# The second norm's matrix work of one image moved behind the next image's second values, into banks of the score buffer

**Trace summary.** The page is one execution under the profiler, slowest core; times in us unless marked ns, Lnnn a source line. Parts: engine busy times, 40 slices in busy tenths (PEclk is TensorE's granted clock), DMA queues, the critical chain, the costliest instruction groups (busy, mean ns, idle before and its releaser), DMA issues.

```text
span 402.7 us, 7088 instructions
## 1 busy us (share of the span) xinstructions
PE 314.5 (78%) x2496; PEld 234.0 (58%) x2496; DVE 248.3 (62%) x940; ACT 134.6 (33%) x368; POOL 117.0 (29%) x146
## 2 busy tenths in 40 slices
PE   3698796996987969969969975547999989407663
PEld 3584585784875857857858754434555544206552
DVE  3747327669668688698695687864555545105764
ACT  4320231331462463443613625430444434300000
POOL 5210103103202221131031033007777777720000
PEclk9999597796896996987977969655999999856998
DMA  6940699999401401413223000005699994149992
GB/s 165 337 167 3 174 330 291 261 359 253 156 25 54 158 33 41 160 57 104 71 72 132 28 33 2 33 33 110 162 271 268 267 273 123 50 191 421 402 390 81
DMA packets 52708, 65.83 MB, mean 163 GB/s; under 512 B 4446, under 2 KB 47568, under 8 KB 52672
## 3 DMA queue, kind: packets, MB, share of 16 engines
q1 hardware_dynamic: 34224, 42.66, 35.0%
q10 hardware_dynamic: 15376, 15.47, 11.0%
q0 software_dynamic: 3072, 7.25, 7.2%
HBM read 46.03 MB, written 21.53 MB: 168 GB/s over the span
## 4 chain that ended last, share of the span: by engine, by line
PE 41%; issue 25%; DMA 11%; DVE 10%; POOL 6%; ACT 4%; SPq 1%; POOLq 0%; DVEq 0%
DMA egu<-y_dram 5%; PE ps_a L1194 5%; PE ps_s L1438 4%; PE ps_o L1293 4%; PE ps_b L1310 4%; PE ps_c L1322 3%; DMA scm<-h_dram,tok_ix 3%; PE ps_o L1289 3%; POOL y_dram L485 3%; PE ps_b L1331 2%; PE ps_o L1246 2%; DMA decay<-h_dram,tok_ix 2%; DVE egu L1098 2%; PE ps_a L1301 2%; POOL rstd L421 2%
## 5 line engine op out<-in xcount | busy, mean ns | idle before, releaser
L421 POOL TENSOR_TENSOR rstd<-ve,half_exp 128x2 f32<-128x2 f32 x15 | 11.1, 737 | 141.6 <-DVE ve L677 141.6
L844 DVE TENSOR_TENSOR scm<-ps_s,decay 128x2048 f32<-128x2048 f32 x16 | 36.6, 2286 | 16.5 <-PE ps_s L1272 16.5
L1464 PE MATMUL ps_a<-egu,ident 128*128 128x256 f32 x48 | 13.8, 446 | 22.9 <-DVE egu L1098 22.9
L1098 DVE TENSOR_TENSOR egu<-egu 128x1536 f32<-128x1536 f32 x8 | 14.0, 1756 | 25.9 <-DMA egu<-y_dram 25.9
L549 ACT ACTIVATE h_both<-rise,place 128x128 bf16<-128x128 f32 x91 | 27.5, 402 | 6.0 <-DVE place L951 6.0
L1438 PE MATMUL ps_s<-egu,x 128*64 128x192 f32 x256 | 29.4, 351 | 0.0
L1293 PE MATMUL ps_o<-scm,v_eo 128*32 128x128 f32 x512 | 25.8, 347 | 1.0
L1464 PEld LDWEIGHTS ps_a<-egu,ident 128*128 128x128 f32 x48 | 10.5, 226 | 26.2 <-issue 18.5
L1310 PE MATMUL ps_b<-gate_sb,h2T 128*128 128x64 f32 x64 | 15.1, 414 | 8.9 <-ACT h2T L571 8.9
L1076 DVE SCALAR_TENSOR_TENSOR z<-z,ps_s 128x96 f32<-128x96 f32 x32 | 8.1, 254 | 22.3 <-ACT z L635 22.2
L1194 PE MATMUL ps_a<-h_both,w_qkv 128*128 128x256 f32 x64 | 19.3, 454 | 2.8 <-ACT h_both L529 2.8
(11 more groups left out here) (259 smaller groups left out, 761.2 us busy)
## 6 DMA issues: line engine op xcount, KB each, us to landing
y_dram<-y_zeros ACTq DMA_DIRECT2D x8, 1536.0 KB, 5.9
egu<-y_dram SPq DMA_DIRECT2D x16, 768.0 KB, 10.0
egu<-in_L_ffn_w_gate SPq DMA_DIRECT2D x16, 384.0 KB, 9.9
egu<-in_L_ffn_w_up SPq DMA_DIRECT2D x16, 384.0 KB, 10.7
ed<-in_L_ffn_w_down SPq DMA_DIRECT2D x16, 384.0 KB, 12.0
mod_b<-mod_dram SPq DMA_DIRECT2D x8, 384.0 KB, 3.8
h_dram<-h2row SPq DMA_DIRECT2D x8, 320.0 KB, 2.3
pre<-in_L_attn_x SPq DMA_DIRECT2D x8, 256.0 KB, 6.1
```

What stands on the lines that cost most here:

```text
L421: g.tensor_tensor(out_, in_, half_exp[:, which], ALU.pow).then_inc(S[done], 1)
L844: v.tensor_tensor(scm[:].rearrange("p r j q t -> p (r j q t)"), ps_s[:].rearrange("p r n -> p (r n)"), decay[:].rearrange("p r j q t -> p ...
L1098: v.tensor_tensor(y[:, :, 0:3], y[:, :, 0:3], y[:, :, 3:6], ALU.add).then_inc(S["y_half"], 1)
L1464: last = mm.matmul(ysum[b % 2][:, C * i:C * i + C], ident[:], y[:, i, j], start=(j == 0), stop=(j == 2))
```

**Timings so far.**

| | us |
|---|---|
| median of 3 runs (lowest, highest) | 404.2 (401.7, 404.49) |
| the profiled execution | 404.41 |
| its span | 402.7 |
| PE busy | 314.5 |
| DVE busy | 248.3 |
| ACT busy | 134.6 |
| POOL busy | 117.0 |
| mean granted share of the TensorE clock | 0.853 |

**Task.**

```python
mod = (silu(c) @ wmod).reshape(8, 6, 1, 256)      # sa, ca, ga, sb, cb, gb for each image
h = layernorm(x) * (1 + ca) + sa
x = x + ga * attention(h)                          # the x2 below
h = layernorm(x) * (1 + cb) + sb                   # the second norm, h2 below
x = x + gb * (routed_experts(h) + shared_expert(h))

# attention: 16 heads of 16, two chunks of 128 tokens for each image
#   scores = q @ k.T * decay mask;  o = scale * (scores @ v + (q * lam) @ state)
#   state carries the first chunk into the second;  rmsnorm twice, then the projection
# routed_experts: logits = h @ gate_w; sigmoid; best 4 of 8 groups; best 6 of 64 experts;
#   every expert takes at most 48 of an image's tokens: silu(h @ w_gate) * (h @ w_up) @ w_down
# shared_expert: silu(h @ ws_gate) * (h @ ws_up) @ ws_down
```

**Change tried.** Five things, all in the loop or its tail:

1. `norm2_transpose(s - 1)` and `logits(s - 1)` leave their place ahead of `values(s, 1)`; with `gate_up(s - 1)` they stand behind `values(s, 1)` and `norm1_transpose(s + 1)`. They write banks 0, 1 and 2 of `ps_s` in place of `ps_a`, `ps_b` and `ps_c`. `scores(s + 1, 0)` now waits for their readers.
2. `shared_down(s - 2)` moves ahead of `values(s, 1)`; `out_stats(s)` moves from the next step's start to a place between the transposes and the logits.
3. On DVE, `residual` is cut in two: `residual_scaled` stays ahead of `mask(s, 1)`; the sum with x, the statistics, and both `norm_apply` stand behind the mask. `shared_out(s - 2)` comes at the end of the same step (it was `shared_out(s - 3)` near the start of the next).
4. On ACT, `oT` and `osq` come first, then `norm2_out`, `norm1_out`, `exponentials` and `tanh_shared`.
5. In step 0, PE's `norm2_columns` stands behind `values(0, 1)`, and DVE's copies of it, now right behind `mask(0, 1)`, ahead of `norm1_apply(1)`. In the tail, `gate_up(6)` is already done in step 7, and DVE does `out_norms(7)` and `shared_out(5)` ahead of `router_scores(6)`.

```diff
         def shared_bank(b):
-            return ps_s[:, b - (B - 3)] if b >= B - 3 else ps_b
+            return ps_o if b == B - 1 else ps_b
         def gate_bank(b):
-            return {B - 2: ps_o, B - 1: ps_s[:, 3]}.get(b, ps_c)
+            return ps_s[:, 3] if b == B - 1 else ps_s[:, 2]
...
 # ScalarE, step(s)
-                if has_prev:
+                act.wait_ge(S["pv"], 2 * s + 2)
+                copy(oT[:].rearrange("p i j t -> p (i j t)"), ps_o[:])
+                a.activation(osq[:].rearrange("p i j t -> p (i j t)"), ps_o[:], ACT.Square).then_inc(S["o_taken"], 1)
+                if s >= 1:
                     norm2_out(s - 1)
-                if has_prev:
+                if s < B - 1:
+                    norm1_out(s + 1)
+                if s >= 1:
                     exponentials(s - 1)
...
 # VectorE, step(s), from the state block on
+                if s >= 1:
+                    residual_scaled(s - 1, 1 - par, hp)
+                mask(s, 1)
+                if s == 0:
+                    norm2_columns()
+                if s >= 1:
+                    residual(s - 1, 1 - par)
+                if s < B - 1:
                     norm1_apply(s + 1)
-                if cur:
-                    mask(s, 1)
-                if before(s, 1):
-                    norm2_columns()
+                if s >= 1:
+                    norm2_apply(s - 1, 1 - par)
                 if s >= 3:
                     add_picks(s - 3)
-                if has_two:
+                if s >= 2:
                     slots(s - 2)
+                    if s < B - 1:
+                        shared_out(s - 2, par)
...
 # TensorE, scores(b, 0)
                     seen(pe, S["mk"], 2 * b)
+                    seen(pe, S["lg_exp"], b - 1)
+                    seen(pe, S["sh_ready"], b - 1)
...
 # TensorE, step(s), from the second scores on
                 if s >= 3:
                     invert(s - 3)
-                if before(s, 1):
+                if s >= 2:
+                    shared_down(s - 2)
+                values(s, 1)
+                if s == 0:
                     norm2_columns()
-                if has_prev:
+                if s < B - 1:
+                    norm1_transpose(s + 1)
+                if s >= 1:
                     norm2_transpose(s - 1)
-                if has_prev:
+                out_stats(s)
+                if s >= 1:
                     logits(s - 1)
-                if cur:
-                    values(s, 1)
-                if has_two:
-                    shared_down(s - 2)
-                if nxt:
-                    norm1_transpose(s + 1)
-                if has_prev and s < B - 1:
                     gate_up(s - 1)
```

More of the change, by code:

```diff
@@ L570, in norm2_out @@
                 for j in range(KC):
-                    last = a.activation(h2T[:, j], ps_a[:, N * j:N * j + N], ACT.Identity,
+                    last = a.activation(h2T[:, j], ps_s[:, 0, N * j:N * j + N], ACT.Identity,
                                         scale=mod_cols[:, 6 + j, b:b + 1], bias=mod_cols[:, 4 + j, b:b + 1])
@@ L831, in residual @@
                 last.then_inc(S["attn_ready"], 1)
+            def residual(b, par):
                 dve.wait_ge(S["attn_ready"], b + 1)
@@ L1022, in step @@
-                if nxt:
-                    norm1_apply(s + 1)
-                if has_prev:
-                    seen(dve, S["h2_mul"], s - 1)
-                    seen(dve, S["h2t_done"], s - 1)
-                    norm_apply(s - 1, [x2[1 - par][:, i] for i in range(NT)], mv2, rstd2, z2, "ln2", "z2_ready")
-                if cur:
-                    mask(s, 1)
-                if before(s, 1):
-                    norm2_columns()
+                rms(s, par)
+                mask(s, 0)
+                state_block(s)
@@ L1035, in step, with norm2_apply @@
                     slots(s - 2)
+                    if s < B - 1:
+                        shared_out(s - 2, par)
+            def norm2_apply(b, par):
+                seen(dve, S["h2_mul"], b)
+                seen(dve, S["h2t_done"], b)
+                norm_apply(b, [x2[par][:, i] for i in range(NT)], mv2, rstd2, z2, "ln2", "z2_ready")
             dve.wait_ge(S["c_lam"], 1)
@@ L1042, in _ @@
             par, hb = (B - 1) % 2, (B - 1) // 2
-            router_scores(B - 2)
             out_norms(B - 1, par)
             shared_out(B - 3, par)
-            residual(B - 1, par, hb)
+            router_scores(B - 2)
+            residual_scaled(B - 1, par, hb)
+            residual(B - 1, par)
             shared(B - 2)
-            seen(dve, S["h2_mul"], B - 1)
-            seen(dve, S["h2t_done"], B - 1)
-            norm_apply(B - 1, [x2[par][:, i] for i in range(NT)], mv2, rstd2, z2, "ln2", "z2_ready")
+            norm2_apply(B - 1, par)
             router_choice(B - 2)
@@ L1358, in step @@
             def step(s, par, h, hp):
-                cur, nxt = not at_end(s, B), not at_end(s, B - 1)
-                has_prev = not before(s, 1) and not at_end(s, B + 1)
-                has_two = not before(s, 2)
-                if has_prev:
-                    out_stats(s - 1)
-                if cur:
-                    project_qkv(s)
-                    scores(s, 0)
-                if before(s, 1):
+                project_qkv(s)
+                scores(s, 0)
+                if s == 0:
                     gate_rows()
@@ L1370, in step @@
                     pe.wait_ge(S["ld_shared"], 80)
-                if has_prev:
+                if s >= 1:
                     project_out(s - 1)
-                if cur:
-                    first_state(s)
-                    values(s, 0)
-                    scores(s, 1)
-                if has_two:
+                first_state(s)
+                values(s, 0)
+                scores(s, 1)
+                if s >= 2:
                     positions(s - 2)
```

72 lines of the change are left out of this document (23 added, 49 removed).

**Effect.** The kernel now needs 3.2% less time.

The changed kernel takes 391.44 us as the median of four runs (388.02 to 393.33). The kernel before takes 403.25 beside it (401.7 to 404.49). The ratio is 0.968, with a 95% interval of 0.964 to 0.973. The forecast was 394.1, with a range of 388.5 to 405.

What follows compares the result with a forecast made beforehand. PE's steps, with waits on DVE and ACT and a half clock behind them, were taken as the bound. 404.41 + 4.0 (step 0) + 0 (step 1) - 15.6 (steps 2 to 6) + 1.5 (tail) = 394.3, or 394.1 against the median; range 388.5 to 405.

Steps and rivals of the forecast that it cites:

- What the reordering gives is almost wholly the clock: Loop steps: a full-clock step is 24.0 us in the new order, hardly less than the old order at that clock.
- one fall among four steps: Steps 2 to 6: how often the clock falls to half, giving a mean step of 24.8 us.
- my two bounds: A step from 2 to 6: 24.0 us at full clock, 27.2 at half clock from the second values on.
- DVE's chain, 24.0: Loop steps: DVE's queue plus its wait for PE bounds a full-clock step, at 24.0 us.
- PE's path, put at 23.5: Loop steps: PE would be at the next step about 23.5 us after the start.
- The wait for `k_lam`: Loop steps: `rms` comes 2 to 3 us later, so PE waits up to 0.6 us.
- Step 0, +4.0: Step 0: z1 of image 1 waits for columns behind second values; +4.0 us, ends +1.0 and +4.5.
- Step 1, 0 with -3 as its end: Step 1: half clock stays likely, with no `shared_down` to fill the wait; 0 us, ends -3 and +1.
- Step 7 and the tail, +1.5: Step 7 on: `project_out(7)` behind `gate_up(6)`, but second values and `osq` sooner; +1.5 us, ends -1 and +3.
- Half clock in every step: Rival, loop: steps stay at 27.2 us, the sum is 406.3; chance 0.20 for every step or most.
- Half clock on the projections: Rival, loop: late falls slow the next step's first and second products; 418.8 us, chance 0.06.
- The new wait of first scores for `shared`: Rival, loop: binds if DVE is 3 us late; steps 25 to 26, sum 399 to 402; chance 0.06.

Runs made afterwards that it cites:

- before_filled: The kernel before, with four dense products that nobody reads in PE's wait for z2, steps 1 to 7: 383.91 us, ratio 0.943.
- after_filled: The changed kernel with unread dense products ahead of second values, z2's transposes and logits, steps 1 to 7: 386.54 us, ratio 0.956.
- fill_step0: after_filled with step 0 in the old order (PE's columns ahead of second values): 379.31 us, ratio 0.942.
- filled_no_rows: after_filled with POOL making only one column of the second norm's rows, so its output is incomplete: 380.56 us, ratio 0.942.
- step0_back: The changed kernel with step 0 alone set back: columns ahead of second values, DVE's copies behind z1's apply: 389.49 us, ratio 0.960.
- mask_behind: The changed kernel with DVE's sum and both applies ahead of the second mask again: 408.11 us, ratio 1.010.
- fill_step0_rows: fill_step0 with POOL's rows made one step later, beside DVE's first mask: 375.08 us, ratio 0.930.

**Why the prediction was right, and where its steps were off.**

- **The mechanism held.** "What the reordering gives is almost wholly the clock": a step of the old order at full clock takes 24.30, with 2 us of added products in its wait (before_filled; predicted 24.0), of the new one 24.88 (after_filled; predicted 24.0). The step before took 27.42.
- **The clock, one fall among four steps.** It fell in four of five, so this count was wrong. But a fall cost less than the 3.2 us between my two bounds: fill_step0, where the clock held, took 123.06 us for steps 2 to 6 with its added products, the changed kernel 126.52, so four falls cost 3.5 together. They came late, on logits, gate and up and, at the start of step 6, on the first products (2.59 for 1.89). I had put the clock's part of the five steps at 4.0 (0.8 each): more falls than I had, each cheaper, so that this term came out near is luck. Second values, on which I had put the fall, stayed at full clock in three of the four.
- **DVE's chain, 24.0.** This term was mis-sized: it is 24.88 where full-clock steps follow each other. PE's path, put at 23.5, was right: steps that DVE doesn't hold take 23.39 to 23.40. I summed DVE's durations from the old trace, where of the small ones only `sel_bf` met POOL. Moved beside POOL's rows, `carry` took 0.78 us on average for 0.19 and `pair_key` 0.59 for 0.17; `e_val`, beside `q_lam`, took 0.61 for 0.32. filled_no_rows took 1.3 us out of each step by making POOL's two instructions short. The wait for `k_lam` came out at 1.65 instead of 0.6; with the rows moved it was 0.33. Five steps at full clock were put at 120.0 and took 123.06 in fill_step0; these 3.1 us, less the 0.5 of the clock's part, are the miss of -13.12 against -15.6.
- **Step 0, +4.0.** It was +2.54. The place of the columns cost 4.16 by itself (32.20 against 28.04 in step0_back), at half clock as foreseen (3.58 us, predicted 3.9). But the rest of the step gained 1.6 (28.04 against 29.66). Of these, 0.7 are the mask's place ahead of z1's apply, which I had counted. About 1.0 is no gain of the change: the clock rose sooner in the step's second products, which took 2.16 us for 3.02 and stand ahead of all that the change moves (before_filled, whose step 0 is that of the kernel before, took 29.13). Second values so began 1.65 us sooner, at 40.58 in the timeline of the changed kernel:

```profile
40.58 0.77 PE L1288 MATMUL ps_o<-q_lam,state 128*128 128x128 f32 x2 [4.18 <-DVE scm L844]
44.03 3.58 PE L1157 MATMUL ps_b<-c_cols,egu 128*128 128x8 f32 x16
```

  They had ended before 44.03, when the columns start, and not at 45.0. The first weights are asked for at 48.01 (predicted 48.9), and no wait for them shows in the loop, as predicted.
- **Step 1, 0 with -3 as its end.** It was -2.26: its first products were still at half clock (3.76), and less of the rest was at half clock than I had reckoned (its mean clock is 0.82, before 0.76). The misses of steps 0 and 1 (-1.5 and -2.3) and that of steps 2 to 6 (+2.5) go against each other, so that the forecast came closer than its terms is luck.
- **Step 7 and the tail, +1.5.** It was +1.47, and the new order keeps such a cost when the clock is held up (59.7 against 57.3). I had put it on gate and up of image 6, ahead of `project_out(7)`. No run takes the tail apart: DVE's new order there may carry part of it, and that stays open.
- **The rivals.** Half clock in every step did not come, but it is what mask_behind shows (27.0 to 27.3, predicted for this case 27.2). Half clock on the projections came once, with 2.59 us for 1.89. The new wait of first scores for `shared` did not bind: they start at 133.25, 7.0 us after their step, as PE's work ahead of them ends.

**What to carry to other kernels.**

If the granted clock falls in a stretch where PE waits often, try first a few dense products that nobody reads in the longest wait: it took a few lines, gave more than the reordering (20 us against 12), and showed at once what a reordering could be worth. Sum a queue's durations from an old trace only for instructions that will meet the same neighbours; when work moves, look at what the other engines do at the new moment. And when an edit is priced by what it does to a clock, count the steps behind it too, since a clock that stays up there is part of its gain.

**What the runs showed of the hardware.**

- Some small DVE instructions that read SBUF end only about when the POOL instruction beside them does. `carry` ended 0.05 us after POOL's 1.27 us product, at 0.96 instead of 0.18. `pair_key` ended 0.04 after the next one, at 0.73 instead of 0.17, but the maxima of `key_top` ran through the middle of the same POOL instruction in their 0.22 us:

```profile
148.00 1.29 POOL L435 TENSOR_TENSOR h2row<-h2row,mod_b 128x512 f32<-128x512 f32 x1
148.22 0.22 DVE L944 MAX8 key_top<-keep 128x8 f32<-128x64 f32 x1
148.60 0.73 DVE L948 TENSOR_SCALAR pair_key<-key_top 128x12 f32<-128x12 f32 x1
```

  The Trainium skill (GPSIMD Engine Reference, "1. Specifications") says that the two engines share their SBUF interfaces and that DVE instructions with two SBUF inputs, or in a mode that takes both ports, contend with POOL's. The trace agrees for `carry`, which has two SBUF inputs, and adds the price: the whole rest of POOL's instruction. That `pair_key` waits and `key_top` doesn't, each with one SBUF input, would fit such a mode, but no run here tells which instruction is in it. In the kernel before, `sel_bf`, also a `TENSOR_SCALAR` with one SBUF input, took 0.45 us beside `q_lam` (164.00, ending 0.08 after it), and 0.23 in the changed kernel. The mask, whose scores come from PSUM, took 2.28 us beside the same POOL rows in fill_step0_rows, and 2.29 without.
- The granted clock can stay at half while the trace shows PE busy. In the changed kernel it was at 0.50 over the end of step 0 and the start of step 1, with PE busy 15.62 of 17 us, the columns, transposes and statistics among its work:

```profile
40.20:57.20 17.00, 15.62 (x79) 13.03 (x80) 2.37 (x12) 3.33 (x6) 2.11 (x3) 0.50 0.84 238
```

  And products that nobody reads can hold it up: with 1.97 us of them in a wait, steps 3 to 6 of before_filled kept 1.00 (the one from 126.08 is shown above), where it had fallen after 4.2 us with 1.0 us of PE's work. They didn't do so in its step 2.
